# Second feed-forward product with output dims on partitions, in three fp32r terms, for groups 0 to 6

## The chip, the cores and the metric

One core of a Trainium2 chip runs the whole program. The metric is the device time of one execution in microseconds (us), lower being better. Three runs of the kernel before gave 454.68, 454.81 and 455.6 us; their median, 454.81, is the time before.

## The reference

The inputs are 32 batches of 128 tokens with 128 features. The first half of the block is cross attention with 16 heads of 64, gated and added to `x`. The second half, where the change lies, is a gated feed-forward block with weights rounded to 8 bits and a rank-16 addition to each:

```
h   = layernorm(x)
h   = gelu(h @ W1.T + b_fc)          # 128 -> 512, W1 = quantised W_fc + 2 * B_fc @ A_fc
y   = h @ W2.T + b_proj              # 512 -> 128, W2 = quantised W_proj + 2 * B_proj @ A_proj
out = x + tanh(g_ffn) * y
```

All of it is float32.

## The kernel before

**Layout.** `X` holds all 32 batches in SBUF, tokens on partitions, 128 columns for each batch, and it is the running sum as well as the result. The attention runs as a software pipeline with one slot for each batch. The feed-forward block works on 8 groups of 4 batches (512 tokens). Its first groups are prepared in the last attention slots, and groups 2 to 7 run after them in a plain loop.

**One group.** For group c:

- DVE takes the statistics of the four batches (`group_stats`, L684 to L692), POOL raises the variance to the power -0.5 (`group_rstd`, L306), and DVE writes the normalised tokens to `xn2` (`group_norm`, L702). POOL then adds the gated output bias to `X` (`group_resid`, L312).
- PE turns the four 128x128 blocks (`turn_x`, L994). ACT copies them rounded to fp32r (`turned_hi`, L432) and DVE subtracts to get the rest (`turned_lo`, L710).
- PE makes the four chunks of the hidden layer, hidden dims on partitions and 512 tokens along the free axis: `ups`, with three fp32r matmuls of 128x512 for each chunk (L768, L769, L770), into PSUM banks A0 to A3. ACT applies Gelu and writes `hid` (`gelu`, L438).
- `downs` (L1025) makes the second product in plain float32 with tokens on partitions: for each of four batches, four matmuls with `hid` as the stationary side and `W2T` as the moving side. The profile counts each of these as two, so a group has 32.
- DVE adds the sum to `X` (`group_out`, L718, and L723 for the halves of the last group), and SP stores the group (L202, L207).

**Order.** Each engine works through its list in the order written, and holds at a semaphore wait until another engine has counted up. The order of the work is written out by hand in five lists. After the attention, PE runs `turn_x(2)`, `downs(0)`, and then for c = 2 to 7: `ups(c)`, `turn_x(c+1)`, `downs(c-1)`, with `downs(7)` last. DVE runs for c = 1 to 8: `turned_lo(c+1)`, `group_stats(c+2)`, `group_norm(c+2)`, `group_out(c-1)`. ACT runs the four `gelu(c, f)` and then `turned_hi(c+1)`. POOL runs `group_rstd(c)` and `group_resid(c)`. Names with c outside 0 to 7 are left out.

The waits that matter: `turn_x(c)` waits for `group_norm(c)` (L988), `ups(c)` for `turned_lo(c)` (L999) and, bank by bank, for the Gelu of the group before (L1007), and `downs(c)` for the last Gelu of its group (L1012). `group_norm(c)` waits for `group_rstd(c)` (L696), and `turned_lo(c)` for `turned_hi(c)`.

Of the kernel before, what the change touches and what calls it, by code (L numbers as in the profile page):

```python
# [6 lines left out]
F32 = mybir.dt.float32  # L7
F32R = mybir.dt.float32r
ALU = mybir.AluOpType
ACT = mybir.ActivationFunctionType  # L10
AX = mybir.AxisListType

P = 128
BATCHES, HEADS, DH = 32, 16, 64
INNER = HEADS * DH
FF, RANK = 512, 16
CHUNKS = FF // P
# [14 lines left out]
GROUPS = BATCHES // 4  # L32
# [24 lines left out]
def build(nc, x, ctx, mask, g_xattn, g_ffn, Wq, Wk, Wv, Wo, bo, W_fc, b_fc, A_fc, B_fc, W_proj,  # L57
          b_proj, A_proj, B_proj, out):
    st = ExitStack()
    with st:  # L60
        def sb(name, shape, dt=F32):
            return st.enter_context(nc.sbuf_tensor(name, shape, dt))

        def sem(name):
            return st.enter_context(nc.semaphore(name))
# [4 lines left out]
        ident = sb("ident", [P, P])  # L70
# [9 lines left out]
        headT = sb("headT", [P, FEATS * P])  # L80
# [7 lines left out]
        Wq_hi = sb("Wq_hi", [P, INNER], F32R)  # L88
        Wq_lo = sb("Wq_lo", [P, INNER], F32R)
        Wk_hi = sb("Wk_hi", [P, INNER], F32R)  # L90
        Wk_lo = sb("Wk_lo", [P, INNER], F32R)
        Wv_hi = sb("Wv_hi", [P, INNER], F32R)
        Wv_lo = sb("Wv_lo", [P, INNER], F32R)
# [5 lines left out]
        W1_hi = sb("W1_hi", [P, FF], F32R)  # L99
        W1_lo = sb("W1_lo", [P, FF], F32R)  # L100
        W2T = sb("W2T", [P, CHUNKS, P])
        bfc = sb("bfc", [P, CHUNKS])
        Afc = sb("Afc", [RANK, P])
        Apr = sb("Apr", [RANK, FF])
# [9 lines left out]
        Wv_raw = probT[:, 0:8].rearrange("p h j -> p (h j)")  # L114

        hid = v[:, :].rearrange("p a b (f t) -> p a (b f) t", f=2)
        xn2 = (xn[:, :].rearrange("p a t -> p (a t)"), CT[:, 0:4 * P])

        A0, A1, A2, A3, T0, T1, O0, O1 = (
            st.enter_context(nc.psum_tensor(n, [P, 512], F32))  # L120
            for n in ("A0", "A1", "A2", "A3", "T0", "T1", "O0", "O1"))
        A, T, O = (A0, A1, A2, A3), (T0, T1), (O0, O1)
# [27 lines left out]
             "turn_done", "thi_done", "tlo_done", "qk_done", "qk_out", "v_done", "v_out",  # L150
             "ln_stats", "ln_rstd", "ln_done", "resid_done"))

        (f_stats, f_rstd, f_norm, f_turned, f_hi, f_lo, f_up, f_gelu, f_down, f_out, f_resid,
         stored) = (sem(n) for n in (
             "f_stats", "f_rstd", "f_norm", "f_turned", "f_hi", "f_lo", "f_up", "f_gelu", "f_down",
# [56 lines left out]
        def _(pool):  # L212
# [40 lines left out]
            def slot(i, c):  # L253
                if there(i, c - 1):
                    normalise(i, c - 1, 3)
                ahead = c % 2 == 1 and pair_there(i, c, 2)
                if ahead:
                    pair_rstd(i, c // 2 + 2)
                if there(i, c):
                    for g in range(3):  # L260
                        normalise(i, c, g)
                if ahead:
                    pair_resid(i, c // 2 + 2)
                    ctx_split(i, c // 2 + 2)
# [39 lines left out]
            def group_rstd(c):  # L304
                pool.wait_ge(f_stats, 5 * c + 5)
                pool.tensor_tensor(rstd[:, :], meanvar[:, :, 1], power[:, :], ALU.pow)\  # L306
                    .then_inc(f_rstd, 1)

            def group_resid(c):
                pool.wait_ge(f_norm, c + 1)  # L310
                xg = X_b[:, 4 * c:4 * c + 4, :]
                pool.tensor_tensor(xg, xg, gbias[:, 1:2, :].to_broadcast([P, 4, P]), ALU.add)\  # L312
                    .then_inc(f_resid, 1)

            def weight_1_lo():
                pool.wait_ge(w1_hi_ready, 1)
                pool.tensor_tensor(W1_lo[:, :], Wt[:, 0, :], W1_hi[:, :].bitcast(F32), ALU.subtract)\
                    .then_inc(w12_ready, 1)

            def weight_2():  # L320
                pool.wait_ge(wprep, 14)
                pool.tensor_tensor(W2T[:, :, :].rearrange("p c d -> p (c d)"), Wt[:, 1, :],
                                   gates[:, 1:2].to_broadcast([P, FF]), ALU.mult).then_inc(w12_ready, 1)

            for b in range(LAST + LEAD, BATCHES + 1):
                slot(LOOPS, b - LAST)
                if b == 26:
                    weight_1_lo()
                    weight_2()
                if b in (27, 29, 31):  # L330
                    group_rstd((b - 27) // 2)
                if b in (28, 30, 32):
                    group_resid((b - 28) // 2)
            for c in range(3, GROUPS):
                group_rstd(c)
                group_resid(c)

        @block.scalar
        def _(act):
# [90 lines left out]
            def turned_hi(c):  # L430
                act.wait_ge(f_turned, c + 1)
                act.activation(tT_hi[:, c % 2], TURN_X[c][:, :], ACT.Copy).then_inc(f_hi, 1)  # L432

            def gelu(c, f):
                act.wait_ge(f_up, 4 * c + f + 1)
                if c >= 2:
                    act.wait_ge(f_down, c - 1)
                act.activation(hid[:, c % 2, f], A[f][:, :], ACT.Gelu, bias=bfc[:, f:f + 1])\  # L438
                    .then_inc(f_gelu, 1)

            fillers = {26: weight_1_hi, 31: lambda: turned_hi(0), 32: lambda: turned_hi(1)}
            for b in range(LAST + LEAD, BATCHES + 1):
                slot(LOOPS, b - LAST, fillers.get(b))
            act.wait_ge(ld_lora, 80)
            for c in range(GROUPS):
                for f in range(CHUNKS):
                    gelu(c, f)
                if 2 <= c + 1 < GROUPS:
                    turned_hi(c + 1)

        @block.vector
        def _(dve):
# [242 lines left out]
            def group_norm(c):  # L695
                dve.wait_ge(f_rstd, c + 1)  # L696
                if c >= 2:
                    dve.wait_ge(f_turned, c - 1)
                else:
                    dve.wait_ge((turn_done, ctx_lo)[c], PAIRS - c)  # L700
                for b in range(4):
                    n = dve.tensor_scalar(xn2[c % 2][:, b * P:b * P + P],  # L702
                                          X[:, (4 * c + b) * P:(4 * c + b + 1) * P],
                                          meanvar[:, b, 0:1], rstd[:, b:b + 1],
                                          ALU.subtract, ALU.mult)
                n.then_inc(f_norm, 1)

            def turned_lo(c):
                dve.wait_ge(f_hi, c + 1)
                dve.tensor_tensor(tT_lo[:, c % 2], TURN_X[c][:, :], tT_hi[:, c % 2].bitcast(F32),  # L710
                                  ALU.subtract).then_inc(f_lo, 1)

            def group_out(c):
                dve.wait_ge(f_resid, c + 1)
                if c < GROUPS - 1:
                    dve.wait_ge(f_down, c + 1)
                    xg = X[:, 4 * c * P:(4 * c + 4) * P]
                    dve.tensor_tensor(xg, T[c % 2][:, :], xg, ALU.add).then_inc(f_out, 1)  # L718
                    return
                for n in range(2):  # L720
                    dve.wait_ge(f_down, c + 1 + n)
                    xg = X[:, (4 * c + 2 * n) * P:(4 * c + 2 * n + 2) * P]
                    dve.tensor_tensor(xg, T[1 - n][:, 0:2 * P], xg, ALU.add).then_inc(f_out, 1)  # L723

            def filler(b):
                if b in (18, 19):
# [27 lines left out]
            for b in range(LAST + LEAD, BATCHES + 2):  # L754
                slot(LOOPS, b - LAST, lambda: filler(b))
            dve.wait_ge(x_done, BATCHES)
            for c in range(1, GROUPS + 1):
                if c + 1 < GROUPS:
                    turned_lo(c + 1)
                if c + 2 < GROUPS:  # L760
                    group_stats(c + 2)
                    group_norm(c + 2)
                group_out(c - 1)

        @block.tensor
        def _(pe):
# [242 lines left out]
                           tT_hi[:, c % 2], tT_lo[:, c % 2]).then_inc(f_up, 1)  # L1009

            def downs(c):
                pe.wait_ge(f_gelu, 4 * c + 4)  # L1012
                if c >= 2:
                    pe.wait_ge(f_out, c - 1)
                else:
                    pe.wait_ge((probT_act, probT_dve)[c], 2 * BATCHES)
                for t in range(4):
                    dst = T[c % 2][:, t * P:t * P + P]
                    if c == GROUPS - 1:

                        dst = T[1 - t // 2][:, t % 2 * P:t % 2 * P + P]
                        if t == 2:
                            pe.wait_ge(f_out, c)
                    for f in range(CHUNKS):
                        m = pe.matmul(dst, hid[:, c % 2, f, t * P:t * P + P], W2T[:, f, :],  # L1025
                                      start=(f == 0), stop=(f == CHUNKS - 1))
                    if t == 3 or (t == 1 and c == GROUPS - 1):
                        m.then_inc(f_down, 1)

            fillers = {20: turn_range, 21: turn_max, 24: lambda: lora_ba(0), 25: lambda: lora_ba(1),  # L1030
                       31: lambda: turn_x(0), 32: lambda: turn_x(1)}
# [4 lines left out]
            ups(1)  # L1036
            slot(LOOPS, BATCHES + 1 - LAST)
            turn_x(2)
            downs(0)
            for c in range(2, GROUPS):  # L1040
                ups(c)
                if c + 1 < GROUPS:
                    turn_x(c + 1)
                downs(c - 1)
            downs(GROUPS - 1)


_INS = ["x", "ctx_1024", "mask_BxS2_bf0", "g_xattn", "g_ffn", "L0_xattn_Wq", "L0_xattn_Wk",
# [36 lines left out]
```

## Time and profile before

| | us |
|---|---|
| median of three runs | 454.81 |
| the profiled execution, its own time | 453.7 |
| its span, first to last instruction | 451.9 |
| PE busy in the span | 443.2 |
| DVE, ACT, POOL busy | 344.1, 329.6, 197.7 |

The profiled execution took 1.8 us more than its span, and 1.1 us less than the median. Busy PE is not PE at its peak, since matmuls overlap. The granted TensorE clock has the mean 1.000 of full speed. The attention lasts until about 401 us of the span, and groups 2 to 7 fill the rest. In the last seventh of the span the page's slices show DVE and ACT busy for about half of the time and POOL for less.

### The profile page before, as it was taken

How to read it: one execution, taken by the hardware profiler on the slowest of the kernel's cores; microseconds unless marked ns; L12 is line 12 of the kernel's file. 1: busy time of each engine (PE TensorE's matmuls, PEld its weight loads, DVE VectorE, ACT ScalarE, POOL GpSimd, SP SyncE). 2: the span in 40 equal slices, each digit the busy share in tenths (PEclk: the TensorE clock that was granted, in tenths of full speed). 3: DMA queues.
4: the chain of work that ended last, by engine and by line, in shares of the span. 5: the costliest groups of instructions: out<-in, count | busy, mean ns of one | idle time of the engine just before them, and what ended most of it. 6: DMA issues, size and time to landing. Idle time of an engine off the chain costs nothing.

```text
span 451.9 us, 13682 instructions
## 1 busy us (share of the span) xinstructions
PE 443.2 (98%) x4484; PEld 409.3 (91%) x4484; DVE 344.1 (76%) x1681; ACT 329.6 (73%) x1278; POOL 197.7 (44%) x221
## 2 busy tenths in 40 slices
PE   7899999999999999999999999999999999999997
PEld 7789999999999999999999998989999998899897
DVE  5787878787878878787878888978879879745541
ACT  5798777777777777777778888766787778645531
POOL 3574444434454435453535353444455445413420
PEclk9999999999999999999999999999999999999999
DMA  6820000000000000000000000000000000001101
GB/s 210 372 91 2 3 2 1 0 0 0 0 0 0 0 0 0 0 0 0 0 3 1 2 2 2 1 3 1 2 1 2 2 1 4 1 0 49 40 31 71
DMA packets 4636, 10.21 MB, mean 23 GB/s; under 512 B 944, under 2 KB 2000, under 8 KB 4336
## 3 DMA queue, kind: packets, MB, share of 16 engines
q1 hardware_dynamic: 3872, 8.48, 5.0%
q10 hardware_dynamic: 720, 1.18, 0.8%
q8 instruction: 24, 0.39, 0.4%
q14 instruction: 20, 0.16, 0.1%
HBM read 7.56 MB, written 2.10 MB: 21 GB/s over the span
## 4 chain that ended last, share of the span: by engine, by line
PE 92%; DVE 4%; issue 1%; POOL 1%; DMA 1%; ACT 0%; DVEq 0%; POOLq 0%
PE A L822 13%; PE T L837 13%; PE O L855 13%; PE O L867 12%; PE A L768 11%; PE A L770 10%; PE A L769 10%; PE T L1025 6%; DVE v L487 1%; DVE prob L512 1%; POOL prob L239 1%; PE A L776 1%; PE O L994 1%; DMA X<-in_x 1%; PE O L919 0%
## 5 line engine op out<-in xcount | busy, mean ns | idle before, releaser
L239 POOL TENSOR_TENSOR prob<-prob,invsum 128x512 f32<-128x512 f32 x128 | 133.6, 1047 | 195.2 <-DVE invsum L520 195.2
L363 ACT ACTIVATE prob<-prob,rowmin 128x128 f32<-128x128 f32 x512 | 198.2, 394 | 0.0
L512 DVE CUSTOM_DVE_ANT_0 prob<-A,bias 128x128 f32<-128x128 f32 x512 | 112.9, 285 | 16.7 <-PE A L822 15.7
L363 ACT ACTIVATION_READ_ACCUMULATOR prob<-prob,rowmin 128x1 f32 x512 | 99.4, 194 | 0.0
L372 ACT ACTIVATE probT<-T 128x512 f32<-128x512 f32 x64 | 37.7, 588 | 79.3 <-PE T L837 79.3
L837 PE MATMUL T<-ident,prob 128*128 128x128 f32 x512 | 68.9, 277 | 1.1 <-POOL prob L239 1.0
L822 PE MATMUL A<-qk 64*128 64x128 f32 x1024 | 66.0, 278 | 2.1 <-DVE v L487 0.7
L822 PEld LDWEIGHTS A<-qk 64*128 64x128 f32 x1024 | 59.8, 188 | 7.9 <-issue 6.1
L357 ACT ACTIVATE qk<-A 128x512 f32<-128x512 f32 x120 | 64.5, 585 | 2.3 <-PE A L770 1.6
L855 PEld LDWEIGHTS O<-probT,v 128*64 128x64 f32 x1024 | 55.2, 137 | 9.6 <-issue 8.9
L855 PE MATMUL O<-probT,v 128*64 128x128 f32 x1024 | 63.2, 276 | 0.4 <-DVE tT_lo L710 0.4
L867 PE MATMUL O<-Wo_sb,headT 128*128 128x128 f32 x512 | 62.9, 275 | 0.0
L837 PEld LDWEIGHTS T<-ident,prob 128*128 128x128 f32 x512 | 56.3, 141 | 6.5 <-POOL prob L239 1.7
L487 DVE COPY v<-A 128x512 f32<-128x512 f32 x62 | 42.5, 686 | 25.7 <-PE A L770 24.8
L867 PEld LDWEIGHTS O<-Wo_sb,headT 128*128 128x128 f32 x512 | 60.0, 192 | 0.1
L533 DVE COPY headT<-O 128x512 f32<-128x512 f32 x64 | 43.6, 689 | 10.0 <-PE O L855 8.8
L526 DVE COPY probT<-T 128x512 f32<-128x512 f32 x64 | 43.6, 681 | 3.3 <-PE T L837 3.3
L512 DVE DVE_READ_ACCUMULATOR2_ANT rowmin<- 128x1 f32 x512 | 42.4, 83 | 0.0
L438 ACT ACTIVATE v<-A,bfc 128x512 f32<-128x512 f32 x32 | 21.7, 689 | 22.3 <-PE A L770 22.1
L768 PE MATMUL A<-tT_hi,Wq_hi 128*128 128x256 f32 x120 | 35.9, 300 | 0.0
L768 PE MATMUL A<-tT_hi,Wk_hi 128*128 128x256 f32 x120 | 33.4, 279 | 0.0
L769 PE MATMUL A<-tT_lo,Wq_hi 128*128 128x256 f32 x120 | 33.4, 278 | 0.0
(162 smaller groups left out, 735.2 us busy)
## 6 DMA issues: line engine op xcount, KB each, us to landing
CT<-in_ctx SPq DMA_DIRECT2D x1, 1792.0 KB, 11.9
out<-X SPq DMA_DIRECT2D x7, 256.0 KB, 2.0
X<-in_x SPq DMA_DIRECT2D x1, 1664.0 KB, 17.9
prob<-in_L_xattn_Wq ACTq DMA_DIRECT2D x2, 256.0 KB, 5.0
prob<-in_L_xattn_Wk SPq DMA_DIRECT2D x2, 256.0 KB, 4.6
Wo_sb<-in_L_xattn_Wo SPq DMA_DIRECT2D x1, 512.0 KB, 12.6
maskb<-in_mask_BxS_bf SPq DMA_DIRECT2D x1, 448.0 KB, 16.9
CT<-in_ctx SPq DMA_DIRECT2D x2, 128.0 KB, 5.1
```

The costliest lines, as they stand in the source:

```text
L239: pool.tensor_tensor(pr, pr, invsum[:, c % 2, 4 * g:4 * g + 4].unsqueeze(2) .to_broadcast([P, 4, P]), ALU.mult).then_inc(prob_done, 1)
L357: act.activation(qk[:, c % 2, j], bank[:, :].rearrange("p (a t) -> p a t", a=2), ACT.Copy).then_inc(qk_out, 1)
L363: e = act.activation(prob[:, c % 2, h, :], prob[:, c % 2, h, :], ACT.Exp, bias=rowmin[:, c % 2, h:h + 1], scale=-1.0, accum_out=rowsum[:, ...
L487: dve.tensor_copy(v[:, c % 2, w // 2, 512 * (w % 2):512 * (w % 2) + 512], bank[:, :])\
L512: m = dve.tensor_tensor_reduce(prob[:, c % 2, h, :], A[g][:, n * P:n * P + P], bias[:, c % 2, :], 1.0, FMAX, ALU.add, ALU.min, rowmin[:, c ...
L768: pe.matmul(dst, w_hi, m_hi, start=True, stop=False)
L769: pe.matmul(dst, w_hi, m_lo, start=False, stop=False)
L770: return pe.matmul(dst, w_lo, m_hi, start=False, stop=True)
L822: m = pe.matmul(A[2 * (j // 4) + e][:, j % 4 * P:j % 4 * P + P], qk[rows, par, j, 0, q], qk[rows, par, j, 1, q], start=True, stop=True)
L837: t = pe.transpose(T[g % 2][:, n * P:n * P + P], prob[:, c % 2, 4 * g + n, :], ident[:, :])
L855: m = pe.matmul(O[j // 4][DH * e:DH * e + DH, j % 4 * P:j % 4 * P + P], v[:, par, r, col:col + DH], probT[:, place(j, e), :], start=True, ...
L867: m = pe.matmul(O0[:, 0:P], headT[:, j * P:j * P + P], Wo_sb[:, j, :], start=(j == 0), stop=(j == FEATS - 1))
```

## The change

`downs(c)` for groups 0 to 6 has the output dims on partitions: the weight is the stationary side and the hidden chunk of 512 tokens is the moving side. Both are split into a rounded fp32r part and the rest, and three products (hi x hi, lo x hi, hi x lo) are added for each of four chunks: 12 matmuls of 128x512 into bank T0. The result lies features on partitions. ACT copies it to `sumT` (`sum_copy`), PE turns its four 128x128 blocks into bank T1 (`turn_back`), and `group_out` adds T1 to `X`.

The hidden chunks are split by `hidden_0` on POOL (chunk 0, both parts), `hidden_hi` on ACT (chunks 1 to 3, rounded part) and `hidden_lo` on DVE (chunks 1 to 3, the rest). The parts lie in two sets of buffers, taken in turn; `hidden_hi(c)` and `hidden_0(c)` for c of 2 or more wait until `downs(c-2)` is done. `weight_2_hi` and `weight_2_lo` split the weight on POOL in slots 28 and 29 of the attention. The second product now runs one group later in the lists, and its result reaches `X` another group later. Group 7 keeps the float32 product, in two halves in banks A0 and A1.

The diff, cut to what orders the work:

```diff
@@ pool
+            def weight_2_hi():
+                pool.wait_ge(w12_ready, 2)
+                pool.tensor_copy(W2_hi[:, :, :], W2T[:, :, :]).then_inc(w2_hi_ready, 1)
+
+            def weight_2_lo():
+                pool.wait_ge(w2_hi_ready, 1)
+                pool.tensor_tensor(W2_lo[:, :, :], W2T[:, :, :], W2_hi[:, :, :].bitcast(F32), ALU.subtract)\
+                    .then_inc(w12_ready, 1)
+
+            def hidden_0(c):
+
+                pool.wait_ge(f_gelu, CHUNKS * c + 1)
+                if c >= 2:
+
+                    pool.wait_ge(f_sum, c - 1)
+                pool.tensor_copy(chunk(hid_hi, c, 0), hid[:, c % 2, 0]).then_inc(h_hi_pool, 1)
+                pool.wait_ge(h_hi_pool, c + 1)
+                pool.tensor_tensor(chunk(hid_lo, c, 0), hid[:, c % 2, 0], chunk(hid_hi, c, 0).bitcast(F32),
+                                   ALU.subtract).then_inc(h_lo_pool, 1)
...
+                if b == 28:
+                    weight_2_hi()
+                if b == 29:
+                    weight_2_lo()
...
+            hidden_0(0)
             for c in range(3, GROUPS):
+                hidden_0(c - 2)
                 group_rstd(c)
                 group_resid(c)
+            hidden_0(GROUPS - 2)
@@ act
             def gelu(c, f):
                 act.wait_ge(f_up, 4 * c + f + 1)
                 if c >= 2:
-                    act.wait_ge(f_down, c - 1)
+
+                    act.wait_ge(h_lo_pool, c - 1)
+                    act.wait_ge(h_lo_dve, (CHUNKS - 1) * (c - 1))
...
+            def hidden_hi(c, f):
+                act.wait_ge(f_gelu, CHUNKS * c + f + 1)
+                if c >= 2:
+                    act.wait_ge(f_sum, c - 1)
+                act.activation(chunk(hid_hi, c, f), hid[:, c % 2, f], ACT.Copy).then_inc(h_hi_act, 1)
+
+            def sum_copy(c):
+                act.wait_ge(f_sum, c + 1)
+                if c >= 2:
+                    act.wait_ge(f_back, c - 1)
+                act.activation(sumT[:, c % 2], T0[:, :], ACT.Copy).then_inc(f_sumT, 1)
...
             for c in range(GROUPS):
+                if c >= 3:
+                    sum_copy(c - 3)
                 for f in range(CHUNKS):
                     gelu(c, f)
                 if 2 <= c + 1 < GROUPS:
                     turned_hi(c + 1)
+                if c < GROUPS - 1:
+                    for f in range(1, CHUNKS):
+                        hidden_hi(c, f)
+            sum_copy(GROUPS - 3)
+            sum_copy(GROUPS - 2)
@@ vector
+            def hidden_lo(c, f):
+                dve.wait_ge(h_hi_act, (CHUNKS - 1) * c + f)
+                dve.tensor_tensor(chunk(hid_lo, c, f), hid[:, c % 2, f], chunk(hid_hi, c, f).bitcast(F32),
+                                  ALU.subtract).then_inc(h_lo_dve, 1)
+
             def group_out(c):
                 dve.wait_ge(f_resid, c + 1)
                 if c < GROUPS - 1:
-                    dve.wait_ge(f_down, c + 1)
+                    dve.wait_ge(f_back, c + 1)
                     xg = X[:, 4 * c * P:(4 * c + 4) * P]
-                    dve.tensor_tensor(xg, T[c % 2][:, :], xg, ALU.add).then_inc(f_out, 1)
+                    dve.tensor_tensor(xg, T1[:, :], xg, ALU.add).then_inc(f_out, 1)
                     return
...
             dve.wait_ge(x_done, BATCHES)
-            for c in range(1, GROUPS + 1):
+            for f in range(1, CHUNKS):
+                hidden_lo(0, f)
+            for c in range(1, GROUPS):
                 if c + 1 < GROUPS:
                     turned_lo(c + 1)
+                if c >= 3:
+                    group_out(c - 3)
+                if c < GROUPS - 1:
+                    for f in range(1, CHUNKS):
+                        hidden_lo(c, f)
                 if c + 2 < GROUPS:
                     group_stats(c + 2)
                     group_norm(c + 2)
-                group_out(c - 1)
+            for c in range(GROUPS - 3, GROUPS):
+                group_out(c)
@@ tensor
             def downs(c):
-                pe.wait_ge(f_gelu, 4 * c + 4)
-                if c >= 2:
-                    pe.wait_ge(f_out, c - 1)
+
+                pe.wait_ge(h_lo_pool, c + 1)
+                pe.wait_ge(h_lo_dve, (CHUNKS - 1) * (c + 1))
+                pe.wait_ge(w12_ready, 3)
+                if c == 0:
+                    pe.wait_ge(probT_act, 2 * BATCHES)
                 else:
-                    pe.wait_ge((probT_act, probT_dve)[c], 2 * BATCHES)
+                    pe.wait_ge(f_sumT, c)
+                for f in range(CHUNKS):
+                    pe.matmul(T0[:, :], W2_hi[:, f], chunk(hid_hi, c, f), start=(f == 0), stop=False)
+                    pe.matmul(T0[:, :], W2_lo[:, f], chunk(hid_hi, c, f), start=False, stop=False)
+                    m = pe.matmul(T0[:, :], W2_hi[:, f], chunk(hid_lo, c, f), start=False,
+                                  stop=(f == CHUNKS - 1))
+                m.then_inc(f_sum, 1)
+
+            def turn_back(c):
+                pe.wait_ge(f_sumT, c + 1)
+                if c == 0:
+                    pe.wait_ge(probT_dve, 2 * BATCHES)
+                else:
+                    pe.wait_ge(f_out, c)
...
+                    m = pe.transpose(T1[:, t * P:t * P + P], sumT[:, c % 2, t * P:t * P + P], ident[:, :])
+                m.then_inc(f_back, 1)
...
             turn_x(2)
-            downs(0)
             for c in range(2, GROUPS):
                 ups(c)
                 if c + 1 < GROUPS:
                     turn_x(c + 1)
-                downs(c - 1)
-            downs(GROUPS - 1)
+                if c >= 3:
+                    turn_back(c - 3)
+                downs(c - 2)
+            turn_back(GROUPS - 3)
+            downs(GROUPS - 2)
+            last_downs(0)
+            turn_back(GROUPS - 2)
+            last_downs(1)
```

## Rows read from the trace of the kernel before

**Rows 1.** The page, part 1: busy time of PE and the others.
```profile
PE 443.2 (98%) x4484; PEld 409.3 (91%) x4484; DVE 344.1 (76%) x1681; ACT 329.6 (73%) x1278; POOL 197.7 (44%) x221
```

**Rows 2.** The chain that ended last, after the attention: start us, us, what.
```profile
401.25 0.44 PE O L994 x4
401.69 3.57 PE T L1025 x32
...
408.06 0.44 PE O L994 x4
408.50 3.57 PE T L1025 x32
...
449.31 0.42 DVE X L723
```

**Rows 3.** The timeline, one pass of the loop: start us, us, engine and line, idle before.
```profile
408.69 0.59 ACT L432 ACTIVATE tT_hi<-O 128x512 fp32r<-128x512 f32 x1
409.31 0.69 DVE L710 TENSOR_TENSOR tT_lo<-O,tT_hi 128x512 fp32r<-128x512 f32 x1 [1.84 <-ACT tT_hi L432]
409.92 0.86 DVE L684 BATCH_NORM_STATS2 stats<-X 128x6 f32<-128x128 f32 x4
411.58 1.02 POOL L306 TENSOR_TENSOR rstd<-meanvar,power 128x4 f32<-128x4 f32 x1 [3.34 <-DVE meanvar L692]
412.64 1.12 DVE L702 TENSOR_SCALAR xn<-X,meanvar,rstd 128x128 f32<-128x128 f32 x4 [1.13 <-POOL rstd L306]
412.82 2.78 ACT L438 ACTIVATE v<-A,bfc 128x512 f32<-128x512 f32 x4 [3.54 <-PE A L770]
413.67 0.68 DVE L718 TENSOR_TENSOR X<-T,X 128x512 f32<-128x512 f32 x1
```

**Rows 4.** The timeline, end of the attention and a release of ACT by PE.
```profile
401.29 0.29 DVE L539 TENSOR_TENSOR X<-O,X 128x128 f32<-128x128 f32 x1 [4.08 <-PE O L867]
...
405.57 0.39 PE L770 MATMUL A<-tT_hi,W_lo 128*128 128x512 f32 x1
...
406.00 2.78 ACT L438 ACTIVATE v<-A,bfc 128x512 f32<-128x512 f32 x4 [3.68 <-PE A L770]
```

**Rows 5.** Lines L428, L597, L247, L268, SBUF to SBUF: ns min/median/max, first and last start.
```profile
L428 ACT ACTIVATE W_hi<-Wt x1: 622/622/622, 327.7 to 327.7; 128x512 fp32r<-128x512 f32 x1
L597 DVE TENSOR_TENSOR Wk_lo<-prob,Wk_hi x1: 686/686/686, 6.2 to 6.2; 128x512 fp32r<-128x512 f32 x1
L247 POOL CAST tT_hi<-CT x15: 393/396/402, 12.4 to 344.6; 128x256 fp32r x8, 128x256 fp32r<-128x256 f32 x7
L268 POOL TENSOR_TENSOR Wk_lo<-prob,Wk_hi x1: 1285/1285/1285, 8.4 to 8.4; 128x512 fp32r<-128x512 f32 x1
```

**Rows 6.** The timeline of POOL in slots 29 and 30 of the attention.
```profile
359.62 1.04 POOL L239 TENSOR_TENSOR prob<-prob,invsum 128x512 f32<-128x512 f32 x1 [2.19 <-DVE invsum L520]
...
371.35 1.04 POOL L239 TENSOR_TENSOR prob<-prob,invsum 128x512 f32<-128x512 f32 x1 [2.69 <-DVE invsum L520]
```

**Rows 7.** Line L926 as in rows 5, its timeline, and the last window: granted clock third from last.
```profile
L926 PE MATMUL A<-ident x24: 275/414/580, 1.5 to 5.6; 128*128 128x128 f32 x24
...
4.25 1.52 PE L926 MATMUL A<-ident 128*128 128x128 f32 x11
...
451.70:451.90 0.20, 0.00 (x0) 0.00 (x0) 0.00 (x0) 0.00 (x0) 0.00 (x0) 0.50 0.00 0
```

**Rows 8.** DVE and POOL instructions that overlap; last, all runs of POOL's L227.
```profile
9.94 0.68 DVE L591 SCALAR_TENSOR_TENSOR Wq_lo<-prob,Wq_hi 128x512 fp32r<-128x512 f32 x1
...
10.11 1.08 POOL L227 TENSOR_TENSOR rstd<-meanvar,power 128x2 f32<-128x2 f32 x1 [0.46 <-DVE meanvar L465]
...
28.43 1.04 POOL L239 TENSOR_TENSOR prob<-prob,invsum 128x512 f32<-128x512 f32 x1
...
28.49 1.32 DVE L473 TENSOR_SCALAR xn<-X,meanvar,rstd 128x128 f32<-128x128 f32 x2 [0.51 <-POOL rstd L227]
...
L227 POOL TENSOR_TENSOR rstd<-meanvar,power x16: 702/707/1077, 5.0 to 337.0; 128x2 f32<-128x2 f32 x16
```

More of the change, by code:

```diff
@@ L101, in build @@
         W2T = sb("W2T", [P, CHUNKS, P])
+        W2_hi = sb("W2_hi", [P, CHUNKS, P], F32R)
+        W2_lo = sb("W2_lo", [P, CHUNKS, P], F32R)
+        H_lo0 = sb("H_lo0", [P, 2 * FF], F32R)
+        H_lo1 = sb("H_lo1", [P, 2 * FF], F32R)
         bfc = sb("bfc", [P, CHUNKS])
@@ L116, in build, with chunk @@
         hid = v[:, :].rearrange("p a b (f t) -> p a (b f) t", f=2)
+        hid_hi, hid_lo = ((Wq_hi, Wq_lo), (Wv_hi, Wv_lo)), ((Wk_hi, Wk_lo), (H_lo0, H_lo1))
+        def chunk(part, c, f):
+            return part[c % 2][f // 2][:, f % 2 * FF:f % 2 * FF + FF]
+        sumT = headT[:, :].rearrange("p (c t) -> p c t", c=2)
         xn2 = (xn[:, :].rearrange("p a t -> p (a t)"), CT[:, 0:4 * P])
@@ L151, in build @@
              "ln_stats", "ln_rstd", "ln_done", "resid_done"))
+        (w2_hi_ready, h_hi_act, h_hi_pool, h_lo_dve, h_lo_pool, f_sum, f_sumT, f_back) = (sem(n) for n in (
+            "w2_hi_ready", "h_hi_act", "h_hi_pool", "h_lo_dve", "h_lo_pool", "f_sum", "f_sumT", "f_back"))
         (f_stats, f_rstd, f_norm, f_turned, f_hi, f_lo, f_up, f_gelu, f_down, f_out, f_resid,
@@ L715, in group_out @@
                 if c < GROUPS - 1:
-                    dve.wait_ge(f_down, c + 1)
+                    dve.wait_ge(f_back, c + 1)
                     xg = X[:, 4 * c * P:(4 * c + 4) * P]
-                    dve.tensor_tensor(xg, T[c % 2][:, :], xg, ALU.add).then_inc(f_out, 1)
+                    dve.tensor_tensor(xg, T1[:, :], xg, ALU.add).then_inc(f_out, 1)
                     return
                 for n in range(2):
-                    dve.wait_ge(f_down, c + 1 + n)
+                    dve.wait_ge(f_down, 1 + n)
                     xg = X[:, (4 * c + 2 * n) * P:(4 * c + 2 * n + 2) * P]
-                    dve.tensor_tensor(xg, T[1 - n][:, 0:2 * P], xg, ALU.add).then_inc(f_out, 1)
+                    dve.tensor_tensor(xg, A[n][:, 0:2 * P], xg, ALU.add).then_inc(f_out, 1)
             def filler(b):
@@ L1011, in downs @@
             def downs(c):
-                pe.wait_ge(f_gelu, 4 * c + 4)
-                if c >= 2:
-                    pe.wait_ge(f_out, c - 1)
-                else:
-                    pe.wait_ge((probT_act, probT_dve)[c], 2 * BATCHES)
-                for t in range(4):
[L1018 to L1023, printed above, removed]
+                pe.wait_ge(h_lo_pool, c + 1)
@@ new lines, in downs, with last_downs @@
+                m.then_inc(f_sum, 1)
[5 more added lines that the diff above has]
+                    pe.wait_ge(f_out, c)
+                for t in range(4):
+                    m = pe.transpose(T1[:, t * P:t * P + P], sumT[:, c % 2, t * P:t * P + P], ident[:, :])
+                m.then_inc(f_back, 1)
+            def last_downs(n):
+                pe.wait_ge(f_gelu, CHUNKS * GROUPS)
+                for t in range(2 * n, 2 * n + 2):
@@ L1024, in downs @@
                     for f in range(CHUNKS):
[L1025 to L1028, printed above, removed]
+                        m = pe.matmul(A[n][:, t % 2 * P:t % 2 * P + P], hid[:, (GROUPS - 1) % 2, f, t * P:t * P + P],
+                                      W2T[:, f, :], start=(f == 0), stop=(f == CHUNKS - 1))
@@ L1030, in _ @@
+                m.then_inc(f_down, 1)
             fillers = {20: turn_range, 21: turn_max, 24: lambda: lora_ba(0), 25: lambda: lora_ba(1),
```

## The prediction

> **What bounds the kernel now.** I read the page's busy shares first, then the chain of waits, then the timeline of one pass of the group loop. PE is busy for 443.2 of 451.9 us and the others are far below it [rows 1]. The chain from 401.69 us to the end is PE back to back: the float32 product takes 3.57 us, `ups` lasts from 405.26 (401.69 + 3.57) to 408.06, which is 2.80 us, `turn_x` takes 0.44, and the next product starts 6.81 us after the one before [rows 2]. The timeline of the pass shows DVE and ACT idle for 1.84 and 3.54 us ahead of `turned_lo` and the Gelus [rows 3]. So PE sets the time, and the other engines have slack that a reader may be tempted to spend.
>
> **What PE saves.** Twelve fp32r matmuls of 128x512 cost the same 2.80 us as the twelve of `ups` [rows 2]. With a `turn_back` at 0.44 that is 3.24 against 3.57 us, so 0.33 us less for each of seven groups: 2.3 us. On PE alone a pass would take 2.80 + 0.44 + 0.44 + 2.80 = 6.48 us.
>
> **What is added elsewhere.** A pass gets three rounded copies and one `sum_copy` on ACT, at 0.62 us each [rows 5] and 0.59 [rows 3]; three subtractions on DVE at 0.69 [rows 5], of which 0.61 counts where they follow one another, as `group_stats` starts 0.61 after `turned_lo` [rows 3]; and on POOL a copy of about 0.78 (twice the 0.396 of half the size) and a subtraction of 1.28 [rows 5]. ACT's 2.78 + 0.59 becomes about 5.7 us and stays below 6.5. DVE's list becomes `turned_lo` 0.61, `group_out` 0.61 (the row's 0.68 less the same overlap), subtractions 1.83, statistics to norm 2.72 (409.92 to 412.64, POOL's 1.02 in it), norm 1.03: 6.8 us [rows 3]. By load alone the pass would stay where it is, at 6.8.
>
> **The order decides.** On PE `turn_x(c+1)` stands ahead of `downs(c-2)`. It needs `group_norm(c+1)`, which DVE runs behind `hidden_lo(c-1)`. That needs `hidden_hi(c-1)` on ACT, which waits for `downs(c-3)` because the buffers alternate. So between the end of one `downs` and the end of the next lies one serial chain, and no pass can be shorter:
> - last matmul done to ACT's start: 0.22 us. In [rows 4] the last matmul starts at 405.57, PE could issue again 0.23 later, and ACT starts at 406.00.
> - first rounded copy 0.62 [rows 5] and a hand-over of 0.07: 0.69.
> - three subtractions: 1.83.
> - statistics, rstd, start of the norm: 2.72 [rows 3].
> - the norm 1.12 [rows 3] and a hand-over to PE: 1.18.
> - `turn_x` 0.44, `turn_back` 0.44, `downs` 2.80 [rows 2].
>
> The sum is 10.3 us against 6.81. `ups(c)` runs beside the copies and the norm, so PE waits about 3.8 us before every `turn_x`.
>
> **From the first instruction to the last.** Up to 401.69 us I count nothing: the weight's two splits on POOL (0.78 and 1.28) fall where it sits idle for 2.19 and 2.69 us [rows 6]. Without that cover `prob` would come late and PE would stand for up to 2.1 us. The rounded copies of group 0 on ACT move the Gelus of group 1 by about 1 us, ahead of `ups(2)`, which is late anyway.
> - DVE is free at 401.5 [rows 4], runs `hidden_lo(0)` (1.83), then `turned_lo(2)` (0.69): `ups(2)` starts at 404.1 and ends at 406.9, with nothing left between `turn_x(2)` and it to hide 2.4 us.
> - DVE then has 0.61 of issue, `hidden_lo(1)` 1.83, 2.72 and 1.18 before `turn_x(3)`: 409.7. `downs(0)` is at 410.1 to 412.9.
> - `downs(1)` to `downs(4)` follow at 10.3 each: 412.9 + 41.4 = 454.3 with unrounded terms.
> - `ups(7)` 2.80 and `turn_back(4)` to 457.6, `downs(5)` to 460.4. `sum_copy(5)` takes 0.22 + 0.59 + 0.07, so `turn_back(5)` is at 461.3 and `downs(6)` ends at 464.6. Two float32 halves at 1.79 with a `turn_back` at 0.44 end PE at 468.6, and the last add starts at 468.8.
> - From the last add to the end of the span is 2.6 us as now (449.31 to 451.9) [rows 2].
>
> The span is then 471.4, that is 19.5 us longer. Against the median that gives 454.8 + 19.5 = 474.3; the profiled execution was at 453.7, and would be at 473.2.
>
> **The clock.** Now PE never rests, but with waits of 3.8 us it does. The granted clock stands at half (1.2 instead of 2.4 GHz) at 451.70 us, 2.3 us after the last matmul [rows 2, 7]. At the start of the kernel 24 equal matmuls run from 1.5 us on. Their median is 414 ns, and eleven of them from 4.25 us on are at 275 ns or little more, since together they take only 1.52 us, (1.52 - 0.28) / 10 = 0.12 from one to the next [rows 7]. So about 2.7 us of work (1.5 to 4.25) went at the low level, and half of it, 1.35 us, was lost. I take this for each long wait: four passes and the wait before `turn_x(3)`, at 1.2 to 1.35 on the chain, is 6 us. The ends are 0 (the clock holds) and 3.7 (all of the work of a pass behind the wait at half speed) times four, 15 us. I take 6, since the row nearest to a restart shows that length. **Forecast: 480 us.**
>
> **The rivals.**
> - *The clock holds*: 474.3. For it, the clock was at full speed for all of the span but its last part. Against it, no wait of this length is in the trace, and the one pause of that kind, at its end, let it fall.
> - *DVE and POOL shut each other out.* POOL's L227 takes 1.08 instead of 0.71 us beside a DVE subtraction with two SBUF inputs, and one of DVE's two norms (1.32 for the pair instead of about 0.6) waits until POOL's L239 is through [rows 8]. In each pass `hidden_0` starts with the rounded copies and its subtraction of 1.28 would go in between DVE's three: 1.3 us on the chain, four times, 5.2 us. With the clock at full speed that gives 479.5, with the fall and longer waits about 488. Against it, no row shows a two-input DVE instruction held by POOL. The Trainium skill (GPSIMD Engine Reference, Key points) says that POOL shares its SBUF interfaces with VectorE and contends with DVE instructions in a two-port mode or with two SBUF inputs. By that rule this rival is the case.
> - *Load alone*: if `group_norm(c+1)` were done before `ups(c)` ends, the pass would be DVE's 6.8 us and the kernel would pay only the late start, about 456. It needs DVE to run ahead of PE by a pass, which the buffer wait of `hidden_hi` forbids.
> - *Faster*: the serial chain does not form, and `turned_lo(2)` is on time; PE then keeps its whole saving of 2.3 us, 452.5. It decides where the norm comes less than 2.8 us after the end of a `downs`; by the sum above it comes 6.6 us after. The same would hold if I have misread which count `hidden_hi` waits for.
> - *The new matmuls don't run at 0.23 us*: they have the shape and type of `ups`, and nothing in the trace speaks for another price.
>
> **How the numbers follow.** Serial chain with the clock's fall, 480: 0.38. Serial chain alone, 474.3: 0.17. Chain, exclusion and fall, 488: 0.26. Chain and exclusion, 479.5: 0.12. Load alone, 456: 0.03. Faster, 452.5: 0.03. Unchanged within 0.2% (0.9 us, about what a measurement of this kernel can tell): 0.01. The range 473 to 489 holds the first four. Faster by over 0.2%: 0.03, within: 0.01, slower: 0.96.
>
> **What would show it.** Right: PE idle ahead of L994's `turn_x`, released by DVE's norm, 3 to 5 us in each of four or five passes; starts of `downs` some 10.3 us apart; DVE idle ahead of `hidden_lo`, released by ACT. The clock rival shows in the granted clock from 410 to 455 us and in matmuls of `downs` longer than 0.40 us. The exclusion shows as one `hidden_lo` of well over 0.69 us, or POOL's subtraction well over 1.28. Wrong: passes of under 7 us, or a PE that waits elsewhere.

## The result and the profile after

The changed kernel takes 487.79 us in the median of four runs, against 455.21 for the kernel before (also four runs, 454.68 to 456.16). The ratio is 1.0726, with a 95% interval of 1.0709 to 1.0743. The profiled execution has a span of 484.9 us, 33.0 more than before.

The page's first rows, which answer to [rows 1]:

```profile
PE 453.0 (93%) x4372; PEld 411.4 (85%) x4372; DVE 362.9 (75%) x1702; ACT 342.6 (71%) x1306; POOL 215.1 (44%) x237
...
PEclk9999999999999999999999999999999998777779
```

PE is now idle for a part of the last fifth, and its clock is down there. The chain of waits starts `ups(2)` and `turn_x(3)` where the prediction had them: `turn_x(3)` is at 409.79 us (forecast 409.7). The waits from 395 us to the end say who holds PE (us in total, times, longest):

```profile
PE O L1068 <- DVE CT L763: 10.5, 3, 4.8
...
PE O L1068 <- DVE xn L763: 9.8, 2, 5.0
...
PE A L842 <- DVE tT_lo L771: 2.5, 1, 2.5
```

L1068 is `turn_x` and L763 is `group_norm`; the last row is `ups(2)` behind `turned_lo(2)`. One pass of the chain that ended last, start us, us, what:

```profile
427.24 0.64 ACT Wv_hi L487
427.90 3.00 DVE H_lo L776 x3
430.90 0.79 DVE stats L745 x4
431.82 0.39 DVE meanvar L750 x4
432.49 1.03 POOL rstd L319
433.54 1.12 DVE CT L763 x4
434.71 1.11 PE O L1068 x4
435.82 0.85 PE T L1108 x4
436.68 0.43 PE T L1095
...
440.57 0.24 PE T L1097
440.89 0.64 ACT Wq_hi L487
```

It is the serial chain that the prediction wrote down: rounded copy on ACT, three subtractions on DVE, statistics, rstd, norm, `turn_x`, `turn_back`, `downs`, and ACT again 13.65 us later. Two members are longer than forecast. The three subtractions take 3.00 us instead of 1.83, and PE's part (`turn_x`, `turn_back`, `downs`) takes 5.9 us (434.71 to about 440.6) instead of 3.7. The timeline of the same pass shows the first of these:

```profile
427.27 0.61 POOL L353 CAST Wv_hi<-v 128x512 fp32r<-128x512 f32 x1 [4.92 <-PE T L1097]
...
427.90 0.69 DVE L776 TENSOR_TENSOR H_lo<-v,Wv_hi 128x512 fp32r<-128x512 f32 x1 [3.78 <-ACT Wv_hi L487]
...
427.97 1.78 POOL L355 TENSOR_TENSOR H_lo<-v,Wv_hi 128x512 fp32r<-128x512 f32 x1
...
428.51 2.39 DVE L776 TENSOR_TENSOR H_lo<-v,Wv_lo 128x512 fp32r<-128x512 f32 x2
```

POOL's subtraction starts just after DVE's first and takes 1.78 us instead of the 1.28 of [rows 5]. DVE's second and third together take 2.39, where two in a row would take 1.29. The windows show the other one (the stretch, its length, the busy time of PE, PEld, DVE, ACT and POOL, then the granted clock, third from last):

```profile
410.00:420.00 10.00, 6.04 (x28) 4.60 (x26) 5.25 (x14) 5.06 (x9) 4.50 (x4) 0.95 0.00 1
420.00:430.00 10.00, 8.89 (x32) 7.10 (x32) 4.39 (x8) 3.36 (x7) 3.67 (x3) 0.71 0.08 28
430.00:440.00 10.00, 5.29 (x18) 4.52 (x19) 4.63 (x17) 2.30 (x4) 2.29 (x2) 0.66 0.07 26
...
460.00:470.00 10.00, 7.98 (x29) 6.72 (x30) 3.54 (x8) 2.39 (x5) 3.77 (x4) 0.66 0.07 27
```

The four `turn_x` from group 4 on start at 421.05, 434.71, 448.37 and 462.02, `turn_x(3)` at 409.79. So the passes take 11.26, 13.66, 13.66 and 13.65 us, against 6.81 before [rows 2].

### The profile page after: what moved, and what is told of

Read it like the earlier page. It is cut to its first block, busy times and chain, and to the rows that moved or that the text cites. A ratio compares the mean times of both kernels' runs of the same rounds, so it can differ in the third digit from the quotient of the medians.

```text
span 484.9 us, 13561 instructions
## 1 busy us (share of the span) xinstructions
PE 453.0 (93%) x4372; PEld 411.4 (85%) x4372; DVE 362.9 (75%) x1702; ACT 342.6 (71%) x1306; POOL 215.1 (44%) x237
## 3 DMA queue, kind: packets, MB, share of 16 engines
q10 hardware_dynamic: 720, 1.18, 0.8%
## 4 chain that ended last, share of the span: by engine, by line
PE 84%; DVE 10%; POOL 2%; issue 2%; DMA 1%; ACT 1%; ACTq 0%; DVEq 0%; POOLq 0%
PE A L896 13%; PE T L911 12%; PE O L929 12%; PE O L941 12%; PE A L842 9%; PE A L844 9%; PE A L843 9%; PE T L1095 2%; PE T L1097 2%; PE T L1096 2%; DVE H_lo L776 2%; DMA X<-in_x 1%; DVE Wk_lo L776 1%; PE O L1068 1%; POOL rstd L319 1%
## 5 line engine op out<-in xcount | busy, mean ns | idle before, releaser
L844 PE MATMUL A<-tT_hi,Wq_lo 128*128 128x256 f32 x120 | 33.4, 278 | 0.0
```

Of the source, the lines that this page charges most:

```text
L844: return pe.matmul(dst, w_lo, m_hi, start=False, stop=True)
```

## The experiments

Three things have to be told apart: the serial chain, DVE and POOL shutting each other out ("exclusion" below), and the clock. Each kernel below is the changed one with one edit, unless it says otherwise. The first five are the e1 to e5 of the expectations. Line numbers shift by a few between them.

The kernel before took 455.21 us beside the changed kernel, 454.22 beside the first four experiments and 454.39 beside the other three. The execution whose trace is used here took 486.72 us, 1.1 less than the changed kernel's median. So a difference between a median below and 487.79 is up to about 1 us too large. Where a sum hangs on it, I take the traces: the time from the start of `turn_x(3)` to the end of the span, which is 75.1 us in the changed kernel.

### The norm ahead of hidden_lo on DVE

```diff
+                if c + 2 < GROUPS:
+                    group_stats(c + 2)
+                    group_norm(c + 2)
                 if c < GROUPS - 1:
                     for f in range(1, CHUNKS):
                         hidden_lo(c, f)
-                if c + 2 < GROUPS:
-                    group_stats(c + 2)
-                    group_norm(c + 2)
```

> Edit: on DVE the statistics and the norm of group c+2 stand ahead of hidden_lo(c). Serial-chain theory: the chain then runs from the end of a downs through POOL instead (0.22, rounded copy 0.61, 0.07, subtraction 1.28, rstd 1.02, norm 1.18, turn_x 0.44, turn_back 0.44, downs 2.80), 8.1 us for a pass in place of 13.65, if the clock stays up; DVE's subtractions no longer overlap POOL's, and PE's wait shrinks to about 1.5 us. Median near 464 us (461 to 470). Rival, load alone (the extra copies and subtractions are the cost, in whatever order): no change, 486 to 489.

Measured: 463.84 us against 454.22, ratio 1.0206 (1.0188 to 1.0223). Passes take 8.18 us. The chain that ended last now goes through POOL, as the expectation said:

```profile
420.94 0.62 POOL Wv_hi L353
...
421.63 1.29 POOL H_lo L355
422.92 0.99 POOL rstd L319
...
423.93 1.12 DVE CT L763 x4
...
425.10 0.65 PE O L1068 x4
425.75 0.44 PE T L1108 x4
```

The same work in another order is 23 to 24 us faster. "The extra copies are the cost" is dead as an explanation. POOL's subtraction is back at 1.29 us, since DVE's three come later, and the granted clock is 1.00 in every window from 410 to 460 us, since PE waits only 1.5 us in a pass. The exclusion isn't gone: POOL's `group_resid` now meets DVE's three subtractions and takes 2.88 us instead of 1.28, but here POOL then still waits 1.1 us for the next `downs`, so it costs nothing.

### POOL's subtraction behind DVE's

```diff
                 pool.wait_ge(h_hi_pool, c + 1)
+                if c >= 2:
+                    pool.wait_ge(h_lo_dve, (CHUNKS - 1) * (c + 1))
```

> Edit: POOL's subtraction in hidden_0(c), c of 2 or more, waits until DVE's three subtractions of the same pass are done. Exclusion theory (DVE with two SBUF inputs and POOL shut each other out): all three DVE subtractions take 0.69 us, the chain is 1.1 us shorter in each of four passes and the median falls by 4 to 6 us, to about 483. Rival (the long DVE subtraction has another cause, or is not on the path): within 1 us of 487.8.

Measured: 480.57 us, ratio 1.0585 (1.0568 to 1.0603), so 7.2 us less than the changed kernel, where 4 to 6 were expected. From `turn_x(3)` to the end the trace has 68.7 us, 6.4 less. The three subtractions take 1.90 us again (chain row):

```profile
427.05 1.90 DVE H_lo L778 x3
```

That is 1.1 us of each of four passes, as expected, or 4.4. The other 2 us came with the clock. The passes are 10.17, 12.77, 13.17 and 11.85 us, with PE waiting 3.7 to 3.9 us before the second to the fifth `turn_x` of the loop. Behind the first three of these waits the clock fell (`turn_x` takes 1.11 us); behind the last, which ends at 457.78, it stayed up (0.66 us):

```profile
450.00:460.00 10.00, 6.34 (x32) 5.00 (x31) 5.24 (x18) 5.06 (x9) 4.17 (x4) 1.00 0.06 22
```

### PE kept at work while it waits

```diff
                 ups(c)
                 if c + 1 < GROUPS:
+                    for _ in range(17 if c > 2 else 17 - 5):
+                        pe.matmul(TURN_X[c][:, 0:P], ident[:, :], ident[:, :], start=True, stop=True)
                     turn_x(c + 1)
```

> Edit: PE runs filler matmuls (ident by ident, 17 of them, 12 in the first pass) into a free bank between ups(c) and turn_x(c+1), where it otherwise waits; they are extra work and change no result. Clock theory: the granted clock stays at full speed, downs(c) takes 2.8 us in place of about 4.2 and the two turns 0.9 in place of 2.0, so each of four passes is about 2.4 us shorter and the median falls by 8 to 10 us, to about 479. Rival (the clock costs nothing on the chain): no change or longer.

Measured: 479.44 us, ratio 1.0553 (1.0535 to 1.057), 8.4 us less. The windows from 410 us on show the clock at 1.00, and `turn_x` and `turn_back` are back at 0.66 and 0.44 us. The chain rows also show that the exclusion stays as it was:

```profile
427.17 3.00 DVE H_lo L776 x3
...
433.98 0.66 PE O L1068 x4
434.63 0.44 PE T L1108 x4
```

Passes after the first take 11.45 us instead of 13.66, 2.2 less. The filler of the first pass was too long, as `ups(2)` ahead of it still ran at the low clock: `turn_x(3)` came at 411.32 instead of 409.79 us. From there to the end the trace has 66.3 us against 75.1, so the clock's whole price is 8.8 us. By the medians it would be 8.4 and these 1.5, 9.9, of which about 1 is the difference between the two sets of runs.

### Both edits

> Edits of e2 and e3 together. If serial chain, exclusion and clock are the whole loss, what is left is the serial chain alone: passes of 10.3 us and a median near 474.3 us (472 to 476). If something else is in it, it stays above 477.

Measured: 473.66 us, ratio 1.0425 (1.0407 to 1.0442). Passes take 10.16, 10.37, 10.35 and 10.36 us. The timeline of one shows DVE's three and POOL's one next to each other and all at their own length:

```profile
424.71 0.69 DVE L778 TENSOR_TENSOR H_lo<-v,Wv_hi 128x512 fp32r<-128x512 f32 x1 [2.04 <-ACT Wv_hi L489]
425.32 1.29 DVE L778 TENSOR_TENSOR H_lo<-v,Wv_lo 128x512 fp32r<-128x512 f32 x2
...
426.75 1.28 POOL L357 TENSOR_TENSOR H_lo<-v,Wv_hi 128x512 fp32r<-128x512 f32 x1 [2.06 <-DVE H_lo L778]
```

This is the serial chain by itself. PE's filler ends at about the same moment as the norm, so PE shows no wait, but it is the norm that sets the pass: it ends at 430.36 us (429.25 + 1.11) and `turn_x` starts at 430.42. The chain costs 473.66 - 454.22 = 19.4 us.

The rest of the account is by the traces, from `turn_x(3)` to the end: 75.1 us in the changed kernel, 68.7 without the exclusion, 66.3 without the clock's falls, 61.9 without both. The clock alone adds 68.7 - 61.9 = 6.8, for three passes in which it fell. The exclusion alone adds 66.3 - 61.9 = 4.4, which is 1.1 for a pass. The changed kernel is 13.2 us above this one. That is 6.8 and 4.4 and another 2.0, about the price of the one more fall that comes when the exclusion makes PE wait longer. The medians are 14.1 apart, about 1 more, as said at the head of this section.

### Norm first on DVE and rstd first on POOL

```diff
-                hidden_0(c - 2)
                 group_rstd(c)
                 group_resid(c)
+                hidden_0(c - 2)
```

on top of the first experiment's edit.

> Edit: the statistics and the norm of group c+2 ahead of hidden_lo(c) on DVE, as in e1, and on POOL group_rstd(c) and group_resid(c) ahead of hidden_0(c-2). Serial-chain theory: no wait for downs is left ahead of the norm, so passes are set by load. By DVE's list alone that is 6.8 us and a median near 459. With exclusion, POOL's subtraction now falls between DVE's three again, and holds up turned_lo and the next statistics: passes of 8 to 9 us, median 464 to 467, no better than e1. Rival (only the chain counts): 459 or less.

Measured: 459.73 us, ratio 1.0122 (1.0107 to 1.0136), passes of 7.17 us. This is near the rival, 459, and 4 to 7 us better than I had written down for the case with exclusion. I had the exclusion fall on DVE again. It fell on POOL:

```profile
427.20 1.02 POOL L319 TENSOR_TENSOR rstd<-meanvar,power 128x4 f32<-128x4 f32 x1
...
429.28 0.69 DVE L776 TENSOR_TENSOR Wk_hi<-v,Wq_hi 128x512 fp32r<-128x512 f32 x1
...
429.45 2.88 POOL L325 TENSOR_TENSOR X<-X,gbias 128x512 f32<-128x512 f32 x1 [1.23 <-DVE xn L763]
429.88 1.29 DVE L776 TENSOR_TENSOR Wk_lo<-v,Wq_lo 128x512 fp32r<-128x512 f32 x2
...
432.26 0.62 POOL L353 CAST Wq_hi<-v 128x512 fp32r<-128x512 f32 x1
...
432.96 1.29 POOL L355 TENSOR_TENSOR Wk_hi<-v,Wq_hi 128x512 fp32r<-128x512 f32 x1
...
434.36 1.02 POOL L319 TENSOR_TENSOR rstd<-meanvar,power 128x4 f32<-128x4 f32 x1
```

DVE's three subtractions stand ready behind one another and run at full pace, and POOL's `group_resid` takes 2.88 us instead of 1.28. But POOL has no slack left for it: rstd, 1.23 us of wait for the norm, `group_resid`, copy and subtraction follow one another, and the next rstd starts 7.16 us after the last (427.20 to 434.36). That is the whole pass, so POOL's list now sets it, with the 1.6 us in it. Without them that loop would take about 5.6 us by the same rows, below the 6.8 forecast for DVE's list; the exclusion costs a pass about 0.35 us here, as an estimate.

### Three sets of buffers

```diff
+        spare = tuple(sb(f"spare{n}", [P, 2 * FF], F32R) for n in range(4))
...
-            return part[c % 2][f // 2][:, f % 2 * FF:f % 2 * FF + FF]
+            return part[c % 3][f // 2][:, f % 2 * FF:f % 2 * FF + FF]
...
-                if c >= 2:
-                    act.wait_ge(f_sum, c - 1)
+                if c >= 3:
+                    act.wait_ge(f_sum, c - 2)
```

The same holds for `hidden_0` on POOL; the third set is the spare one.

> Edit: three sets of buffers for the hidden parts instead of two, so hidden_hi(c) and hidden_0(c) wait for downs(c-3), the order of all lists unchanged. Serial-chain theory: the wait for downs(c-2) closed the chain; now hidden_hi(c) follows its Gelu. A longer chain over two passes is left, Gelu, turned_hi, hidden_hi, hidden_lo, statistics, norm, turn_x: passes of 8.3 to 9.2 us, median 465 to 470. Rival (the order on DVE alone makes the loss, whatever the buffers): 485 or more.

Measured: 469.18 us, ratio 1.0315 (1.03 to 1.0331), passes of 8.8 us. The order of every list is the changed kernel's, so the wait for `downs(c-2)` is a necessary link of the chain: with it gone the kernel gains 18 to 19 us. What is left runs without `downs`:

```profile
429.60 0.68 DVE X L784
430.28 2.38 DVE H_lo L776 x3
432.66 0.79 DVE stats L745 x4
...
434.25 1.03 POOL rstd L320
435.30 1.12 DVE xn L763 x4
436.47 0.67 PE O L1068 x4
437.16 0.61 ACT tT_hi L472
```

DVE's list, with the norm last in it, then `turn_x`, `turned_hi` and DVE again. The exclusion is in this number too: in this pass POOL's subtraction starts first, beside a DVE add with one input in PSUM, which it doesn't disturb, and DVE's first subtraction takes 1.26 instead of 0.69 us:

```profile
429.60 0.68 DVE L784 TENSOR_TENSOR X<-T,X 128x512 f32<-128x512 f32 x1
429.61 1.30 POOL L355 TENSOR_TENSOR H_lo<-v,Wv_hi 128x512 fp32r<-128x512 f32 x1
430.19 1.26 DVE L776 TENSOR_TENSOR H_lo<-v,Wv_hi 128x512 fp32r<-128x512 f32 x1
```

The clock's fall is in it as well: `turn_x(4)` takes 1.11 us behind a wait of 2.7 us, and the granted clock is 0.50 from 446 to 448 us, just after a wait of 2.1 us.

### The split product one group sooner

Group 0 keeps the float32 product in its old place; the split product of groups 1 to 6 runs where the float32 one ran, and DVE's list is in a new order. The waits and `sum_copy` are shifted to match, and group 7's float32 product is cut into four parts, with `turn_back(6)` behind the first:

```diff
             turn_x(2)
+            first_downs()
             for c in range(2, GROUPS):
                 ups(c)
                 if c + 1 < GROUPS:
                     turn_x(c + 1)
                 if c >= 3:
-                    turn_back(c - 3)
-                downs(c - 2)
+                    turn_back(c - 2)
+                downs(c - 1)
...
+            for c in range(1, GROUPS):
+                if c + 2 < GROUPS:
+                    group_stats(c + 2)
+                if c + 1 < GROUPS:
+                    turned_lo(c + 1)
+                if c < GROUPS - 1:
+                    hidden_lo(c, 1)
+                    hidden_lo(c, 2)
+                if c + 2 < GROUPS:
+                    group_norm(c + 2)
+                if c < GROUPS - 1:
+                    hidden_lo(c, 3)
+                if c != 2:
+                    group_out(0 if c == 1 else c - 2)
```

> Edit: group 0 keeps the float32 product in its old place, groups 1 to 6 have the split product, and it runs in the pass in which the float32 product ran (downs(c-1), turn_back(c-2) behind turn_x(c+1)). hidden_hi(c) then waits for a downs that is long done. DVE's order is statistics, turned_lo, two of hidden_lo, norm, the third hidden_lo, group_out. Theory: PE's saving of 0.33 us for each of six groups is all that could be won (2.0 us), DVE's list takes 6.8 us of a pass and gives some back; the median is 452.5 to 455.5, equal to before within 0.5%. Rival (the split product costs something of its own): above 458.

Measured: 451.96 us in the median of six runs against 454.39, ratio 0.9956 (0.9942 to 0.9969). It beats both kernels, the one before by about 2 us (1.4 to 2.6 by the interval), and lies 0.5 us below the range I had written down, 452.5 to 455.5: DVE's list gave nothing back. PE is the bound again, back to back:

```profile
420.79 0.44 PE O L1067 x4
421.23 0.44 PE T L1115 x4
421.66 0.23 PE T L1102
...
427.26 0.44 PE O L1067 x4
427.69 0.44 PE T L1115 x4
```

A pass takes 6.47 us, which is the sum that the prediction made for PE alone (6.48).

## Why the prediction came out as it did

The range held the result and its side was right, but the forecast of 480 us was 7.8 low: the case that came was the one with a chance of 0.26, with the chain, the exclusion and the clock's fall together, at 488. That its number fits so well is in part luck. Its terms with rows behind them give 474.3 + 5.2 + 6 = 485.5; the exclusion was 0.8 too dear in it and the clock 2.8 too cheap, and "longer waits" brought 2.5 that no row was given for. The steps of the prediction, one by one:

- **The new matmuls** run at 0.23 us, as in `ups`: right.
- **PE's list at 6.48 us** for a pass: right, the last experiment runs at 6.47. **DVE's list at 6.8** was too long. It counts POOL's rstd of 1.02 as idle time of DVE; the last experiment fills that gap with subtractions, and the same DVE work fits into 6.47.
- **The serial chain**: 10.3 us a pass and 474.3 for the kernel were forecast, 10.36 and 473.66 were measured once the other two effects were taken away. The times along the way fit too: `ups(2)` at 404.22 us for 404.1 and `turn_x(3)` at 409.79 for 409.7. Undoing either link, the order on DVE or the buffer wait, takes about 23 or 18 us back, most of the price of the clock's falls included.
- **The clock**: the mechanism was right and the term was too small. I took 6 us, 1.2 to 1.35 for a wait, from the 2.7 us of slow work at the start of the kernel. Measured were 8.8 us with the exclusion there and 6.8 without, 2.2 to 2.3 us for each pass in which it fell. There were four such waits, where I counted five: the one before `turn_x(3)` was 1.0 us, as most of `ups(2)` itself ran at the low clock. The slow stretch behind such a wait is longer than the one at the start of the kernel: `turn_x` and `turn_back` take 1.11 and 0.85 us instead of 0.66 and 0.44, and the first seven matmuls of `downs` 0.43 instead of 0.23 each.
- **The exclusion** is the step that failed. I gave it 0.38 in all and left it out of the forecast, since no row showed DVE held with two SBUF inputs. It costs 1.1 us for a pass (1.3 was the rival's price) and 4.4 for the kernel (5.2), and one more fall of the clock. The row on POOL's L227 [rows 8] showed half of it, and the Trainium skill (GPSIMD Engine Reference, Key points) names two SBUF inputs as a case of contention. The trace agrees: a pair of subtractions at 2.39 instead of 1.29 us.
- **The attention** was counted at nothing: right. The last add of the attention (L600) starts at 401.34 us, against 401.29 before [rows 4].

Why DVE waited for POOL in the changed kernel, while POOL waited for DVE in the fifth experiment, was only argued: in the one DVE's second subtraction also had to wait for ACT's copy, in the other all three were ready. In the sixth POOL's was simply first. No run separates this.

## What to carry to other kernels

An added step is priced by where it stands in its engine's list, not by its load: follow, from each new wait, what is queued behind it and whether that comes back to the wait. Here a loop of that kind cost 19 us although no engine's own list was longer than the old pass, and nearly the same work in another order won 2. Where PE begins to wait for several microseconds, count its clock as well, and where DVE instructions with two SBUF inputs meet POOL's, count one of the two as waiting.

## What the runs showed of the hardware

- Where a DVE subtraction with two SBUF inputs met POOL's subtraction or `group_resid` in the passes shown, one of them waited. Which of them pays depends on the timing: 1.1 us on DVE in the changed kernel, 0.6 on DVE in the sixth experiment, 1.6 us on POOL's `group_resid` (2.88 instead of 1.28 us) in the fifth. A DVE add with one input in PSUM ran beside POOL's subtraction, both at their own length (0.68 and 1.30 us). It isn't only the two-input subtractions: DVE's 128x4 tensor_scalar behind the statistics takes 0.17 us in the changed kernel, and 0.44 in the fifth experiment and 1.18 in a pass of the last one, each time ending within 0.03 us of the end of POOL's subtraction beside it.
- The granted clock fell behind all four waits of 4.8 to 5.0 us in the changed kernel, behind three of four waits of 3.7 to 3.9 us when the exclusion was gone, and never in the passes of the first experiment, where PE waited 1.5 us. Waits in between went either way. In `ups(2)`, behind a wait of 2.5 us, it fell from 405 to 409 us in the changed kernel, where the chain ran through DVE and it cost nothing, but not in the trace with both edits, behind the same wait. With three sets of buffers it fell behind a wait of 2.7 us and just after one of 2.1, and held behind one of 2.2.
- At 1.2 GHz a 128x512 fp32r matmul takes 0.43 us from one to the next and at 2.4 GHz 0.23.
